# First layer of a two-layer attention kernel: GpSimd adds the halves of six value-product steps before the output projection

### What does this kernel compute?

```python
def _L0_xattn_ref(x, cond, Wq, bq, Wk, bk, Wv, bv, Wo, bo):
    ...
    H, W = (HEADS, WINDOW)          # 8, 16
    q = _pointwise(Wq, bq, x)       # einsum('oc,bct->bot')
    k = _pointwise(Wk, bk, cond)
    v = _pointwise(Wv, bv, cond)
    ...
    idx = jnp.arange(T)[:, None] + jnp.arange(W)[None, :]
    k_win = k[:, :, idx].reshape(B, H, hd, T, W)
    v_win = v[:, :, idx].reshape(B, H, hd, T, W)
    qh = q.reshape(B, H, hd, T)
    dots = jnp.einsum('bhdt,bhdtw->bhtw', qh, k_win) * scale
    attn = jax.nn.softmax(dots, axis=-1)
    out = jnp.einsum('bhtw,bhdtw->bhdt', attn, v_win)
    out = out.reshape(B, C, T)
    return _pointwise(Wo, bo, out)
...
x = x + jnp.tanh(g_xattn[0]) * _L0_xattn_ref(_layernorm(x), ctx_4096, ...)
```

### Which lines change?

`PAIRED = 6`. After each of the steps 0 to 5 of `av`, GpSimd adds the second half of the half slot (window places 2 and 3) to the first half (places 0 and 1), in place, 128x512 each (`add_pairs`). `out_step` of these steps then waits for that addition and does four matmuls instead of eight; steps 6 and 7 are as before. The order on TensorE is changed as well: before, the spread of round m stands between out steps; now the spreads of rounds 1, 2 and 3 come as soon as one, three and five value products are read, with out step 0, steps 1 and 2, and steps 3 to 7 behind them. On GpSimd `add_ffn` now comes behind the six additions.

```diff
+PAIRED = 6
...
+            def add_pairs():
+
+                for n in range(PAIRED):
+                    z = half_slot(n)
+                    pool.wait_ge(s.av_read, n + 1)
+                    pool.tensor_tensor(z[:, 0:SLOT // 4], z[:, 0:SLOT // 4], z[:, SLOT // 4:SLOT // 2],
+                                       ALU.add).then_inc(s.pairs_added, 1)
...
                 if after:
                     root()
+                add_pairs()
                 if before2:
-                    pool.wait_ge(s.bc_done, ROUNDS * i + 1)
                     add_ffn(i - 2)
...
             def out_step(n):
 
                 par = n % 2
-                for w in range(GW):
+                if n < PAIRED:
+                    pe.wait_ge(s.pairs_added, n + 1)
+                    if n == PAIRED - 1:
+                        pe.sem_clear(s.pairs_added)
+                else:
+                    pe.wait_ge(s.av_read, n + 1)
+                    if n == STEPS - 1:
+                        pe.sem_clear(s.av_read)
+                last_w = GW // 2 if n < PAIRED else GW
+                for w in range(last_w):
                     for r in range(2):
...
-                for n in range(STEPS):
-                    pe.wait_ge(s.av_read, n + 1)
-                    if n == STEPS - 1:
-                        pe.sem_clear(s.av_read)
-                    if n % 2 == 0 and n // 2 + 1 < ROUNDS:
-                        spread_round(n // 2 + 1)
-                    out_step(n)
+                for m in range(1, ROUNDS):
+                    pe.wait_ge(s.av_read, 2 * m - 1)
+                    spread_round(m)
+                    for n in ((0,), (1, 2), (3, 4, 5, 6, 7))[m - 1]:
+                        out_step(n)
```

More of the change, by code:

```diff
@@ L229, in build @@
                 heads_done heads_turned spread_ready q_projected k_projected v_projected q_copied k_copied v_copied
-                qk_done d_done diff_read exp_done p_ready bc_done av_read w_done r_read xo2_ready x1_done
+                qk_done d_done diff_read exp_done p_ready bc_done av_read pairs_added w_done r_read xo2_ready x1_done
                 x1_ready a_link x2_stored x2_turned x2T_ready logits_done logits_read r_link routed gated g_done u_done
```

### What does the profiler show before the change?

The page is one execution under the profiler, slowest core; times in us unless marked ns, Lnnn a source line. Parts: engine busy times, 40 slices in busy tenths (PEclk is TensorE's granted clock), DMA queues, the critical chain, the costliest instruction groups (busy, mean ns, idle before and its releaser), DMA issues.

```text
span 1013.9 us, 21232 instructions
## 1 busy us (share of the span) xinstructions
PE 889.5 (88%) x7910; PEld 575.3 (57%) x7911; DVE 762.2 (75%) x1135; ACT 263.9 (26%) x473; POOL 267.2 (26%) x363
## 2 busy tenths in 40 slices
PE   4789999999999999999998649999999389999997
PEld 1466566656665665556555526666656356665553
DVE  5688888888889888988887665565564467777773
ACT  1112111211121112111211003444444144444442
POOL 2011101110111111110101174465560344444431
PEclk9799999999999999999999859999999599999999
DMA  6011101110111100000000514445433222222210
GB/s 219 18 47 63 63 12 50 62 62 25 37 62 62 35 27 31 31 21 10 21 11 2 183 53 118 141 128 171 136 131 120 76 84 83 83 83 83 83 62 32
DMA packets 32296, 71.46 MB, mean 70 GB/s; under 512 B 6160, under 2 KB 6288, under 8 KB 32016
## 3 DMA queue, kind: packets, MB, share of 16 engines
q1 hardware_dynamic: 25568, 50.15, 13.9%
q0 software_dynamic: 6400, 20.98, 7.3%
q10 hardware_dynamic: 304, 0.01, 0.0%
HBM read 50.14 MB, written 20.97 MB: 70 GB/s over the span
## 4 chain that ended last, share of the span: by engine, by line
PE 46%; DVE 22%; POOL 13%; issue 10%; DMA 5%; DVEq 1%; ACT 1%; POOLq 1%; SPq 0%; ACTq 0%
PE ps L1094 44%; POOL rstd L399 4%; DVE w_exp L758 4%; DVE w_exp L728 3%; DMA work<-x_rows,cols 3%; DVE stats L689 3%; DVE X L1008 2%; PE ps L1098 2%; POOL veps L396 2%; POOL work L460 2%; POOL w_exp L482 2%; DVE w_exp L1019 2%; POOL cols L457 1%; DMA w_exp<-y_slots,cols 1%; DVE X L768 1%
## 5 line engine op out<-in xcount | busy, mean ns | idle before, releaser
L1094 PE MATMUL ps<-w_exp,work 128*32 128x256 f32 (+1 forms) x1504 | 208.1, 411 | 15.0 <-DVE w_exp L728 8.2
L758 DVE TENSOR_TENSOR w_exp<-ps,work 128x1024 f32<-128x1024 f32 x128 | 152.8, 1218 | 31.7 <-PE ps L1094 31.6
L1094 PEld LDWEIGHTS ps<-w_exp,work 128*32 128x32 f32 (+1 forms) x1504 | 115.8, 138 | 101.9 <-issue 44.8
L728 DVE TENSOR_TENSOR w_exp<-work 128x1024 f32<-128x1024 f32 (+1 forms) x96 | 146.5, 1569 | 5.2 <-ACT work L530 5.2
L1094 PE MATMUL ps<-w_exp,w_att 64*64 64x256 f32 (+1 forms) x2080 | 142.8, 391 | 2.1 <-ACT w_exp L663 0.7
L396 POOL TENSOR_SCALAR veps<-mv 128x1 f32<-128x1 f32 x64 | 26.9, 420 | 424.3 <-DVE mv L694 423.9
L1094 PEld LDWEIGHTS ps<-work,w_shared 128*128 128x128 f32 x1024 | 119.3, 195 | 12.8 <-issue 12.7
L1094 PE MATMUL ps<-work,w_shared 128*128 128x128 f32 x1024 | 125.2, 282 | 0.0
L1094 PE MATMUL ps<-work 32*128 32x256 f32 (+1 forms) x1156 | 92.8, 392 | 28.2 <-DVE w_exp L758 24.0
L1094 PE MATMUL ps<-w_exp 64*64 64x64 f32 (+1 forms) x1152 | 111.2, 271 | 3.8 <-DVE w_exp L1019 1.6
L1094 PEld LDWEIGHTS ps<-w_exp,w_att 64*64 64x64 f32 (+1 forms) x2080 | 77.9, 135 | 51.0 <-issue 21.9
(11 more groups left out here) (145 smaller groups left out, 1035.7 us busy)
## 6 DMA issues: line engine op xcount, KB each, us to landing
y_slots<-work SPq DMA_DIRECT2D x48, 256.0 KB, 2.9
ctx_t<-in_ctx SPq DMA_DIRECT2D x32, 256.0 KB, 3.0
w_exp<-in_w_gu SPq DMA_DIRECT2D x16, 512.0 KB, 3.7
X<-in_x SPq DMA_DIRECT2D x16, 256.0 KB, 3.9
w_exp<-in_w_dn SPq DMA_DIRECT2D x16, 256.0 KB, 4.2
x_rows<-work SPq DMA_DIRECT2D x16, 256.0 KB, 2.0
out<-w_exp SPq DMA_DIRECT2D x16, 256.0 KB, 2.0
w_shared<-in_w_sgu SPq DMA_DIRECT2D x1, 2048.0 KB, 9.4
```

Of the source, the lines that this page charges most:

```text
L728: dve.tensor_tensor(zr[slot][:, at * T:(at + nw) * T].rearrange("p (w t) -> p w t", w=nw), q.unsqueeze(1).broadcast_to([P, nw, T]), window ...
L758: dve.tensor_tensor(half_slot(n).rearrange("p (w c t) -> p c w t", w=GW, c=4), ps[:, bank:bank + 2, :].rearrange("p b (h w t) -> p (b h) w ...
L1094: return pe.matmul(out, lhsT, rhs, start=start, stop=stop, **kw)
```

### How fast was the old version?

| | |
|---|---|
| median of 3 runs | 1017.73 us |
| profiled execution, its own time | 1015.65 us |
| its span | 1013.9 us |
| TensorE matmul busy | 889.5 us, 88% |
| VectorE busy | 762.2 us, 75% |
| ScalarE busy | 263.9 us, 26% |
| GpSimd busy | 267.2 us, 26% |
| mean granted TensorE clock | 0.956 |

### What was predicted before the run?

The prediction took VectorE to bound the first layer. Ending its waits before steps 4 and 6 was to save 0.6 us a tile over 16 tiles, about 9.6 us, giving 1008 us, range 1003 to 1015.

### What happened to the run time?

The edit cost 0.69% of the run time.

The changed kernel is slower: 1025.74 us (median of 4 runs) against 1017.62 us. Two more of its runs took 1022.18 and 1024.14 us; over all six the ratio is 1.0069 with a 95% interval of 1.0038 to 1.0099. The profiled execution took 1020.21 us, its span is 1017.4 us; the one of before had 1013.9 us.

A forecast was written before the change was run, and what follows sets the result against it.

The forecast's parts named there:

- VectorE sets the pace of the first layer: First layer: VectorE is busy for 388.41 of 440 us and leads; TensorE's granted clock is 1.00.
- shorter matmuls pay only through its waits: TensorE, first layer: a paired step costs 0.5 instead of 0.95 us, but shorter work in itself pays nothing.
- The waits of 0.23 and 0.61 us in front of value products 4 and 6 go away: VectorE's waits before steps 4 and 6: spreads no longer stand behind out products; step 6 starts at 312.15, not 312.76.
- The gain is 0.6 us a tile, 9.6 us: First layer: 0.6 us saved a tile over 16 tiles, about 9.6 us, giving 1008 us.
- It comes from the order of the spreads, the halved matmuls pay nothing in themselves: TensorE: round 3's spread starts at 310.9 instead of 311.55, no longer behind out products; shorter work alone pays nothing.
- An addition of 128x512 takes 1.09 us and keeps up with products at 1.22 us: GpSimd: adds at 1.09 us keep up with one step per 1.22 us; the last pair is added by 313.3.
- VectorE does not slow under an addition: VectorE beside GpSimd's adds: a value product under one took its usual 1.23 us, so no slowing was expected.
- The last out steps end earlier: End of the tile: products of steps 6 and 7 end about 0.6 us earlier, so the residual is not held.
- The strongest way to slower: GpSimd adds sharing memory take 2.2 us, next tile's first product waits some 4 us: about 1080 us; slower overall 0.12.

### Why was the prediction wrong?

The prediction was 1008 us, faster, and the kernel got slower, 1.0069 times the time before (1.0038 to 1.0099). The cause is one thing that it left out. VectorE has two small comparisons of 128x16 between value products 3 and 4, of the form tensor and scalar, and these stand still while GpSimd adds: the first until the running addition ends (0.27 us), the second through the whole next one (1.31 us), 785 ns on average instead of 226. That is 1.12 us a tile (a tile is one of the 16 passes of the first layer's loop), more than the change gains. Four runs show it. With the comparisons moved behind the last value product, and nothing else, the changed kernel took 1010.02 us and 32.89 us a tile, against 34.05 in the change and 33.53 before. With the comparisons in their place but written as an operation of two tensors it took 1008.51 us and 32.92 us a tile. With additions in an unused tile, put into the kernel before, the comparisons slowed to 789 ns and the kernel took 1022.02 us. And with the same useless additions kept 0.14 us apart the comparisons took 297 ns, and the kernel 1017.87 us.

Point by point:

- VectorE sets the pace of the first layer, and shorter matmuls pay only through its waits: right. TensorE lost 36 us of busy time in the stretch from 60 to 500 us, and the tile did not get shorter by it.
- The waits of 0.23 and 0.61 us in front of value products 4 and 6 go away: right. The time that VectorE stood idle ahead of value products fell by 0.70 us a tile.
- The gain is 0.6 us a tile, 9.6 us: right in size, but only where the comparisons are out of the way: 0.64 us a tile (33.53 less 32.89) with them moved, 0.61 with them in two-tensor form. The medians of these kernels lie 5.4 and 9.2 us under that of the kernel before on the same chip.
- It comes from the order of the spreads, the halved matmuls pay nothing in themselves: half right. The new order with full out steps makes the tile 0.31 us longer, since the next tile's first product then waits 0.4 us, probably for the out steps piled up behind the last spread. Halved steps in the old order take off 0.24 us (33.57 against 33.81 us, both with the comparisons behind the last value product), so they do pay something. The gain needs both.
- An addition of 128x512 takes 1.09 us and keeps up with products at 1.22 us: wrong by a sixth. On two halves of one slot it took 1.27 us, so the additions follow each other with next to no gap. This is a mis-sized term, and it matters for the comparisons: in the run with gaps of 0.14 us they lost little, and additions of 1.09 us would have left about 0.13 us each, an estimate from 1.22 less 1.09. Why it is 1.27 and not 1.09 us was not tested.
- VectorE does not slow under an addition: this step failed. It was read from one value product that ran under an addition in 1.23 us, and carried over to all of VectorE's operations in that phase. The value products indeed kept 1.22 us. The comparisons between them did not, and the trace before had no addition under a comparison to read it from.
- The last out steps end earlier, so that the residual (the addition of the tile's result to its input) is not held: wrong. In the change it waited 0.32 us a tile, 0.2 us more than before.
- The strongest way to slower, additions of 2.2 us that delay the next tile to 1080 us, was the wrong one: an addition took 1.27 us, and it was VectorE that waited.

The Trainium skill's page "SBUF — State Buffer" says, under "Who interferes with whom", that an operation of one tensor and a scalar can enter a mode in which it takes the pair of ports that VectorE shares with GpSimd, and that whoever comes first then keeps the pair for its whole instruction. The trace agrees with such a hold: the first comparison ended at 310.29 us, 0.03 us after the running addition, and the second at 311.51 us, 0.03 us after the next one. That the comparisons were in this mode no run shows. By the same page an operation of VectorE with two inputs in SBUF can also be held up by a GpSimd operation that reads SBUF. The trace with two-tensor comparisons agrees in part: there too the first ended 0.03 us after the running addition, but the second took 0.16 us and was not held through the next one.

What stays open: the two profiles differ by 3.5 us, and a second profile of the changed kernel is 4.3 us longer than the same one of before, while the medians of the timed runs differ by 8.1 and 6.4 us. The thirteen inner tiles account for 6.8 us; the first tile, whose length differs from run to run (35.74 and 37.04 us in two profiles of the changed kernel), gives part of it back. Three of the slower runs of the changed kernel (1025.4 to 1026.6 us) have a mean granted clock of 0.947 or 0.948, where its faster ones have 0.953 to 0.960; but another at 1026.1 us has 0.955, and no profile caught one.

### What carries over to other kernels?

Before work is handed to GpSimd, list every operation that VectorE does at that moment, the smallest included, by its form: here two comparisons of 128x16 cost more than six halved matmul steps gained. Put such operations where GpSimd is still, or try them in the form of two tensors; here one line in another form made a change that lost 0.7% into one that gains 0.7%. Look at such operations one by one and not by their mean, which here hid that the first waited 0.04 us and the second 1.08 us longer. And when TensorE is not the bottleneck, look for the wait of the leading engine that a new order ends: here shorter steps alone took off 0.24 us a tile, and with the new order 0.92 us.

### What did the runs show of the hardware?

- A small comparison of tensor and scalar on VectorE (128x16) that began while GpSimd added ended 0.03 us after the addition did. A second one right behind it was held through the whole next addition if that was ready: 1.31 us. With gaps of 0.14 us between the additions the second took 0.22 us. The pair took 1.49 us with additions of 1.27 us one behind the other, 0.51 us with the gaps, and 0.36 us without additions.
- The same comparisons as an operation of two tensors took 0.35 us for the pair under additions one behind the other. The first was held to the end of the running addition as well (0.26 us), the second took 0.16 us, and the next addition 1.30 us instead of 1.27.
- An addition of one half of a slot to the other took 1.27 us, in the changed kernel and in an unused tile alike, where one of the same size between two tiles (`add_ffn`) took 1.09 us.
- The granted clock fell from 1.00 (2.4 GHz) to 0.5 (1.2 GHz) for some microseconds in the midst of the first layer in several of the kernels with halved out steps: tiles of 33.7 to 35.8 us instead of 32.8 to 33.6. In the profiles of the kernel before (33.53 us) and of the change (34.05 us) no inner tile was long. With matmuls of zeros in two of TensorE's waits, three such tiles in a profile became one. What brings the clock down was not found.
